# Attention stages of a fused macaron layer: four barriers out, weight splitting moved into the first feed-forward run's drain, keys normalised two tiles ahead

**Profile.** One profiled execution on the slowest core, in us unless ns is written; L12 is line 12 of the kernel. 1 busy time (PEld: TensorE's weight loads), 2 busy tenths in 40 slices (PEclk: granted clock), 3 DMA queues, 4 the chain that ended last, 5 costly groups with the idle time before them and its releaser, 6 DMA issues.

```text
span 5188.9 us, 70844 instructions; the slowest of 8 cores (5173.4 to 5188.9 us)
## 1 busy us (share of the span) xinstructions
PE 4339.3 (84%) x25620; PEld 2437.0 (47%) x25620; DVE 2295.6 (44%) x3480; ACT 2153.4 (42%) x3363; POOL 1367.2 (26%) x1256
## 2 busy tenths in 40 slices
PE   1469999997865777899996777799999469999997
PEld 1446666663332333444443333344444246666663
DVE  4788888870222221122222222122222288888871
ACT  3678888873212221111111222111111278888873
POOL 0026666666000000000000000000000016666667
PEclk9699999998887889999998888999999699999999
DMA  7634444432121110111012111101110434444431
GB/s 244 231 114 144 138 135 139 139 98 73 61 82 61 33 33 25 45 37 37 37 37 93 37 33 33 36 26 37 37 37 33 146 118 132 141 143 135 136 114 53
DMA packets 147405, 449.39 MB, mean 87 GB/s; under 512 B 14425, under 2 KB 47193, under 8 KB 143474
## 3 DMA queue, kind: packets, MB, share of 16 engines
q1 hardware_dynamic: 103730, 386.14, 23.2%
q10 hardware_dynamic: 43328, 58.73, 3.3%
HBM read 352.53 MB, written 92.27 MB: 86 GB/s over the span
## 4 chain that ended last, share of the span: by engine, by line
PE 66%; ACT 11%; DVE 10%; issue 5%; DMA 4%; POOL 3%; ACTq 1%; DVEq 0%; POOLq 0%; SPq 0%
PE pma L585 23%; PE po L585 20%; PE po L559 10%; PE pma L510 10%; POOL c_F_tmp L1369 2%; DVE c_F_y L925 2%; ACT c_F_out L1185 1%; ACT c_F_y L1124 1%; ACT c_F_k L1142 1%; DVE c_F_y L928 1%; ACT c_F_y L1189 1%; DVE pma L877 1%; ACT c_F_abs L1133 1%; POOL c_F_tmp L1371 1%; DVE c_F_ln L910 1%
## 5 line engine op out<-in xcount | busy, mean ns | idle before, releaser
L510 PE MATMUL pma<-c_F_k,c_F_m1T 128*128 128x257 bf16 x8192 | 994.9, 275 | 139.8 <-DVE c_F_y L928 136.4
L559 PE MATMUL po<-c_F_m2T,c_F_k 128*128 128x512 bf16 x4096 | 966.2, 382 | 85.7 <-ACT c_F_out L1185 85.7
L510 PEld LDWEIGHTS pma<-c_F_k,c_F_m1T 128*128 128x128 bf16 x8192 | 795.3, 98 | 358.6 <-issue 166.0
L1369 POOL TENSOR_TENSOR c_F_tmp<-c_F_y,c_F_s2bc 128x512 f32<-128x512 f32 x512 | 652.2, 1274 | 600.3 <-ACT c_F_k L1142 382.6
L1340 POOL TENSOR_TENSOR c_r_x<-c_r_x,c_a_ob 128x1024 f32<-128x1024 f32 x32 | 75.1, 2348 | 2637.3 <-DMA c_r_x<-x1d 2637.3
L559 PEld LDWEIGHTS po<-c_F_m2T,c_F_k 128*128 128x128 bf16 x4096 | 397.4, 98 | 500.5 <-issue 117.4
L925 DVE SCALAR_TENSOR_TENSOR c_F_y<-pma,c_convc,c_F_y 128x512 f32<-128x512 f32 x512 | 383.6, 749 | 187.8 <-ACT c_F_y L1124 187.8
L1124 ACT ACTIVATE c_F_y<-pma,c_convb,c_convc 128x512 f32<-128x512 f32 x512 | 397.7, 777 | 140.1 <-DVE pma L877 103.3
L1371 POOL TENSOR_SCALAR c_F_tmp<-c_F_tmp,c_magic,c_onesc 128x512 f32<-128x512 f32 x512 | 404.3, 790 | 91.1 <-POOL c_F_tmp L1369 89.7
L1189 ACT ACTIVATE c_F_y<-c_F_y 128x512 f32<-128x512 f32 x512 | 321.2, 627 | 240.7 <-DVE c_F_y L928 240.0
L1142 ACT ACTIVATE c_F_k<-c_F_tmp,c_nmagic 128x512 bf16<-128x512 f32 x512 | 364.2, 712 | 111.4 <-POOL c_F_tmp L1371 111.4
(11 more groups left out here) (240 smaller groups left out, 6277.4 us busy)
## 6 DMA issues: line engine op xcount, KB each, us to landing
c_F_m1T<-m1Td SPq DMA_DIRECT2D x256, 512.0 KB, 3.9
c_F_x<-x_in SPq DMA_DIRECT2D x64, 512.0 KB, 4.2
c_F_x<-x2d SPq DMA_DIRECT2D x64, 512.0 KB, 4.3
c_F_xr<-x_in SPq DMA_DIRECT2D x32, 512.0 KB, 6.2
x1d<-c_F_out SPq DMA_DIRECT2D x32, 512.0 KB, 7.0
c_l_x<-x1d SPq DMA_DIRECT2D x32, 512.0 KB, 3.3
c_r_x<-x1d SPq DMA_DIRECT2D x32, 512.0 KB, 3.4
x2d<-c_r_x ACTq DMA_DIRECT2D x32, 512.0 KB, 2.7
```

What stands on the lines that cost most here:

```text
L510: ins = q.e.matmul(pma[G % 2][:, 255 + 257 * h:512 + 257 * h], f_m1T[G // 2 % NM][:, (j % 2 * NDC + dc) * 128:(j % 2 * NDC + dc + 1) * 128 ...
L559: ins = q.e.matmul(po[:, e * 512:(e + 1) * 512].rearrange('p (c n) -> p c n', c=4), f_k2[:, lo:lo + 128], blocks(f_m2T, 4 * e * H + j * 12 ...
L1369: v.tensor_tensor(two(tmp), y, s2, ALU.mult).then_inc(*pool_done.after(run, 'scaled', pair))
```

**Starting point.**

- measured: 5281.62 us, median of 3 (5207.72 to 5364.67)
- profiled execution: 5190.49 us, span 5188.9 us (cores 5173.4 to 5188.9)
- TensorE busy, whole span: 4339.3 us (84%), mean granted clock 0.939 on the slowest core
- VectorE / ScalarE / GpSimd busy: 2295.6 / 2153.4 / 1367.2 us
- TensorE waits before the key transposes, for ScalarE's `l_ln` high part: 272.1 us in 32 waits
- TensorE waits for the split of `Wk` (`p_k`): 40.7 us in one wait
- granted clock, 2150 to 2750 us (rows of sequence 0): 1.00, TensorE busy throughout
- granted clock, 1600 to 1650 us (keys of sequence 0): 0.77, TensorE busy 29.14 of 50 us
- granted clock, 1200 to 1230 us (drain): 0.83, TensorE busy 20.11, GpSimd 27.88 of 30 us

**Reference program.**

```python
def attn(x, Wq, bq, Wk, bk, Wv, bv, Wo, bo):
    Q = x @ Wq + bq;  K = x @ Wk + bk;  V = x @ Wv + bv
    scores = (Q @ K.T) / sqrt(1024)
    return softmax(scores, axis=-1) @ V @ Wo.T + bo

x = x + 0.5 * ffn(layernorm(x))      # first run
x = x + attn(layernorm(x))
x = x + 0.5 * ffn(layernorm(x))      # second run
```

**Patch.** The four inner kinds of barrier go; one stays ahead of the second feed-forward run. SBUF is laid out anew, so that the attention's buffers lie over buffers of the feed-forward run that fall free early. The pieces of `Wo` (m = 0 to 7) and the first half of `Wv` (8 to 11) are loaded and split in the drain, with the transposes of `Wo` and the matmuls of the output bias in it; the rest of `Wv` is loaded after the run's last store. `Wq` and `Wk` are split between the evictions of the first product. The products with the biases `bq` and `bk`, 48 matmuls of 512 columns and 216 of one column, become multiply-adds on VectorE and 11 fp32 matmuls that sum over partitions. In the key stage the norm of tile i+2 is issued during tile i's values, values alternate between two bank pairs (`po`, `pma[0]`), queries use the other pair two blocks per step from step 4 on, and eight remain for the end. The first two key tiles of a sequence are normalised in the stage before. In the row stage a scores group waits for its own bank's exp, not for the last one.

```diff
+DRAIN = NHC * NG
+P_LOAD = [DRAIN + 1] * 2 + [DRAIN + 7 + 4 * m for m in range(6)] + [DRAIN + 36, DRAIN + 37] + [DRAIN + 38] * 2 + [None] * 20
+P_HIGH = [DRAIN + 5 + 4 * m for m in range(8)] + [DRAIN + 38 + m for m in range(4)]
+KEY_AT = 24
...
     def tensor_program(q):
         q.wait_ge(*ld_const.at('all'))
         ffn_matmuls(q, 0)
-        barrier(q, 't', 1)
         product_matmuls(q)
-        barrier(q, 't', 2)
         for s in range(NSEQ):
             key_matmuls(q, s)
-            barrier(q, 't', 3 + 2 * s)
             row_matmuls(q, s)
-            barrier(q, 't', 4 + 2 * s)
+        barrier(q, 't', 1)
         ffn_matmuls(q, 1)
...
+            if run == 0 and G in P_HIGH[0:NDC]:
+                product_transposes(q, P_HIGH.index(G))
+            if run == 0 and G == DRAIN + 41:
+                output_bias(q)
...
+    def v_bank(i):
+
+        return po if i % 2 else pma[0]
...
     def small_products(q):
 
-        q.wait_ge(*act_done.at('p ob'))
+        ones = onesc.to_broadcast([128, 128])
+        q.wait_ge(*act_done.at(0, 'out', 4 * NG - 1))
         for h in range(2):
-            for mc in range(NDC):
-                bias = [b[:, mc:mc + 1].to_broadcast([128, 128]) for b in p_bs['k']]
-                ins = three(q, po[:, h * 512:(h + 1) * 512], bias, cols(p_w['q'], mc * D + h * 512, 512),
-                            mc == 0, mc == NDC - 1)
-        ins.then_inc(*prod_done.after('ub'))
+            q.e.matmul(po[:, h * 512:(h + 1) * 512], ones, p_acc[0][:, h * 512:(h + 1) * 512], start=True, stop=True)
         for dc in range(NDC):
...
+            q.e.matmul(pst[:, dc:dc + 1], p_acc[1][:, dc * 128:(dc + 1) * 128], onesc, start=True, stop=True)
+        q.e.matmul(pst[:, NDC:NDC + 1], ones, p_bb[:, NDC:NDC + 1], start=True, stop=True
+                   ).then_inc(*prod_done.after('small'))
...
     def key_matmuls(q, s):
...
+        def values(i):
+            q.wait_ge(*act_done.at('l T', s, i, 0))
+            q.wait_ge(*vec_done.at('l T', s, i, 1))
+            if i >= 2:
+                q.wait_ge(*vec_done.at('l V', s, i - 2))
...
         for i in range(NKC):
             if i + 1 < NKC:
-                transposes(i + 1)
...
+                key_transposes(q, s, i + 1)
+            values(i)
+            if i >= 4:
+                for n in range(2 * i - 8, 2 * i - 6):
+                    queries(n)
+        for n in range(2 * NKC - 8, 2 * NKC):
+            queries(n)
 
     def row_matmuls(q, s):
         def scores(i, g):
-            if i and g == 0:
-                q.wait_ge(*act_done.at('exp', s, i - 1, NKG - 1))
+            if i:
+                q.wait_ge(*act_done.at('exp', s, i - 1, g))
...
+            if i == NKC and s + 1 < NSEQ:
+                key_transposes(q, s + 1, 0)
             if i:
                 values(i - 1)
...
     def product_scalars(q):
...
+        for n in range(2 * NDC):
+            split_high(q, 2 * NDC + n)
+            product_high(q, n)
...
     def key_scalars(q, s):
...
+        for i in range(NKC):
+            if i + 1 < NKC:
+                key_copy_scalars(q, s, i + 1)
+            if i + 2 < NKC:
+                key_norm_scalars(q, s, i + 2)
             q.wait_ge(*v_done.at(s, i))
-            a.activation(a_V[0][:, i * D:(i + 1) * D], po, ACT.Copy).then_inc(*act_done.after('l V', s, i))
...
+            a.activation(a_V[0][:, i * D:(i + 1) * D], v_bank(i), ACT.Copy).then_inc(*act_done.after('l V', s, i))
+            if i >= 4:
+                for n in range(2 * i - 8, 2 * i - 6):
+                    query(n)
```

More of the change, by code:

```diff
@@ L210, in build @@
     f_m2T = sb.take('F_m2T', NHC * D, BF16)
+    f_k2 = sb.take('F_k2', NK2 * 512, BF16)
+    f_s2bc = [sb.take(f'F_s2bc{i}', TG, F32) for i in range(2)]
+    f_tmp = [sb.take(f'F_tmp{i}', 512, F32) for i in range(2)]
+    f_xr = sb.take('F_xr', D, F32)
+    f_out = sb.take('F_out', D, F32)
     f_y = sb.take('F_y', 2 * NY * 256, F32)
@@ L219, in build @@
     f_k1tm = f_sq.bitcast(BF16)[:, 0:D]
[L220 to L223, removed]
+    f_xe = sb.take('F_xe', D, F32)
+    f_abs = [f_xe[:, i * TG:(i + 1) * TG] for i in range(2)]
+    k1e_at = sb.top
     f_k1e = sb.take('F_k1e', NDC * NE, BF16)
@@ L242, in half_piece @@
         return place[:, n % 2 * 2048:(n % 2 + 1) * 2048]
-    stage()
-    a_ub = sb.take('a_ub', D, F32)
-    a_ob = sb.take('a_ob', D, F32)
+    sb.top = ffn_end
     a_c = sb.take('a_c', NDC, F32)
@@ L273, in build @@
[L273 to L280, removed]
+    p_b = {w: sb.take(f'p_b{w}', NDC, F32) for w in 'qkv'}
+    p_bs = [sb.take(f'p_bs{hl}', NDC, BF16) for hl in 'hl']
@@ new lines, in build, with over @@
+    p_bb = sb.take('p_bb', NDC + 1, F32)
+    sb.top = k1e_at
+    l_st = [sb.take(f'l_st{i}', 8, F32) for i in range(2)]
+    r_st = [sb.take(f'r_st{i}', 16, F32) for i in range(2)]
+    def over(kb, name, n, dtype):
+        sb.top = floor + kb * 1024
+        return sb.take(name, n, dtype)
+    a_m = [over(16 * i, 'a_m' + 'hl'[i], NDC * D, BF16) for i in range(2)]
+    a_vo = [over(32 + 16 * i, 'a_vo' + 'hl'[i], NDC * D, BF16) for i in range(2)]
+    p_acc = [over(4 * i, f'p_acc{i}', D, F32) for i in range(2)]
@@ new lines, in build @@
+    r_P = [over(4 * i, 'r_P' + 'hl'[i], S, BF16) for i in range(2)]
+    r_PT = [over(8 + 4 * i, 'r_PT' + 'hl'[i], S, BF16) for i in range(2)]
+    r_x = [over(16 + 4 * i, f'r_x{i}', D, F32) for i in range(2)]
+    r_q = [[over(32 + 4 * i + 2 * j, f'r_q{i}' + 'hl'[j], D, BF16) for j in range(2)] for i in range(2)]
+    r_e = [over(40 + 8 * i, f'r_e{i}', S, F32) for i in range(2)]
+    a_V = [over((64, 132)[i], 'a_V' + 'hl'[i], NKC * D, BF16) for i in range(2)]
+    a_K = [over((100, 172)[i], 'a_K' + 'hl'[i], NDC * S, BF16) for i in range(2)]
@@ new lines, in build @@
+    p_w = {w: [over(at + 16 * i, f'p_{w}' + 'hl'[i], NDC * D, BF16) for i in range(2)]
+           for w, at in (('k', 64), ('v', 100), ('q', 132), ('o', 172))}
+    a_ob = over(164, 'a_ob', D, F32)
+    a_ub = over(168, 'a_ub', D, F32)
+    p_bo = over(168, 'p_bo', D, F32)
+    p_x = [over(204 + 4 * i, f'p_x{i}', D, F32) for i in range(4)]
+    p_ow = [[over(212 + 4 * i + 2 * j, f'p_ow{i}' + 'hl'[j], D, BF16) for j in range(2)] for i in range(2)]
+    l_x = [over(204 + 4 * i, f'l_x{i}', D, F32) for i in range(2)]
@@ L282, in signal @@
+    l_ln = [over(212 + 2 * i, 'l_ln' + 'hl'[i], D, BF16) for i in range(2)]
+    l_junk = l_ln[1]
+    l_q = [[over(at + 2 * i, f'l_q{at}' + 'hl'[i], 1024, BF16) for i in range(2)] for at in (216, 96)]
     def signal(name):
@@ L394, in ffn_loads @@
                 m1_pair(G // 2 + NM)
+            if run == 0:
+                for m in range(4 * NDC):
+                    if G == P_LOAD[m]:
+                        product_load(q, m)
             if quad(G) and quad(G)[2] == 1:
@@ L445, in key_loads, with product_load @@
-    def key_loads(q, s):
[L446 to L456, removed]
+    def product_load(q, m):
+        if m == 0:
+            q.wait_ge(*vec_done.at(0, 'hs', NG * NHC - 1))
+            for w in 'qkv':
+                q.e.dma_start(out=p_b[w], in_=d_bx[w]).then_inc(*ld_b.after_dma('columns'))
+        if 2 <= m < NDC + 2:
+            q.wait_ge(*vec_done.at('p lo', m - 2))
+        elif m == NDC + 2:
+            q.wait_ge(*at_tr.at(2 * NDC - 1))
+        elif m >= NDC + 4:
+            q.wait_ge(*vec_done.at('p lo', m - 4))
+        i = m % 2 if m < NDC else m % 4
+        w, t = 'ovqk'[m // NDC], m % NDC
+        q.e.dma_start(out=p_x[i], in_=d_wx[w][t * 128:(t + 1) * 128, :]).then_inc(*ld_p[i].after_dma(m))
+        if m == NDC + 3:
+            q.wait_ge(*pool_done.at(0, 'scaled', NG * NHC - 1))
+            q.e.dma_start(out=p_bo[0:1, :], in_=d_bx['o']).then_inc(*ld_b.after_dma('all'))
@@ new lines, in key_load @@
+    def key_load(q, s, i):
+        r = s * S + i * 128
+        if i >= 2 or s:
+            q.wait_ge(*vec_done.at('l r', *((s, i - 2) if i >= 2 else (s - 1, i + 14))))
+        else:
+            q.wait_ge(*vec_done.at('p lo', 4 * NDC - 2 + i))
+        q.e.dma_start(out=l_x[i % 2], in_=d_x1[r:r + 128, :]).then_inc(*ld_l[i % 2].after_dma(s, i))
+    def key_loads(q, s):
+        if s == 0:
+            for m in range(4 * NDC):
+                if P_LOAD[m] is None:
+                    product_load(q, m)
+            for i in range(NKC):
+                key_load(q, s, i)
+            return
+        q.wait_ge(*sc_done.at(s - 1, NKC - 1, NKG - 1))
+        q.wait_ge(*vec_done.at('r lo', s - 1, NKC - 1))
+        q.wait_ge(*st_mv.at('m'))
+        for hl in range(2):
+            q.e.dma_start(out=a_vo[hl], in_=d_vo[hl]).then_inc(*ld_vo.after_dma(s))
+        for i in range(2, 4):
+            key_load(q, s, i)
+        q.wait_ge(*pv_done.at(s - 1, NKC - 1))
+        q.wait_ge(*st_x[(NKC - 1) % 2].at('a', s - 1, NKC - 1))
+        q.wait_ge(*st_x[(NKC - 2) % 2].at('a', s - 1, NKC - 2))
+        for hl in range(2):
+            q.e.dma_start(out=a_m[hl], in_=d_m[hl]).then_inc(*ld_mv.after_dma(s))
```

(223 more changed lines are left out.)

291 lines of the change are left out of this document (102 added, 189 removed).

**After the run.** The edit saved 9.4% of the run time.

The change takes the kernel to 4720.92 us; against the runs of the kernel before on the same chip the ratio is 0.9058 (95% interval 0.9008 to 0.9108). The profiled execution took 4720.33 us, its span 4718.8 us, where 5188.9 us stood before: 470.1 us less. TensorE's busy time fell by only 107.9 us (4339.3 to 4231.4), its share of the span rose from 84% to 90%, and the mean granted clock of the slowest core from 0.939 to 0.973.

The account below looks back on a forecast made before the run. TensorE was taken to set the end in the attention, with gaps in product and key stages. Savings of 121 + 142 + 140 + 38 = 441 us, from between the median 5281.6 and the quickest time, gave 4805 us, range 4715 to 4900.

Parts of the forecast that it names:

- The key stage: Key stages: 497 us to become 355 in sequence 0, saving 142 us, and 140 us saved in sequence 1.
- the stalls: First steps of a key stage: normalisation, now parallel to values, should fit in them but for a microsecond or two.
- The product stage: Last feed-forward matmul to first values matmul: 332 us to become about 211 us, a saving of 121.
- Between the sequences: From 2812.3 to 2852.7 us: the store, barrier, reload and first norms go, 38 us of 40.
- The row stages: Attention's row stages, TensorE busy throughout at a granted clock of 1.00: should keep their times.
- The total: Whole kernel: savings of 121 + 142 + 140 + 38 = 441 us, likeliest time 4805 us.
- a base set too high: Whole kernel's starting time: the median of 5281.6 us would give 4841 us, the quickest time 4767 us; likeliest put at 4805.
- The rival: Attention's roughly 2300 us: granted clock falls to 0.78 once TensorE hardly pauses, about 5480 us; chance of slower 0.01.

**Why the prediction was right.**

**The main cause.** The larger part of the gain is the order of work on ScalarE and VectorE in the key stages. In the kernel before, ScalarE and VectorE met the eviction of a tile's values ahead of the next tile's norm in their programs, and the values were what TensorE was still making; so the norm could not start until TensorE had finished, and TensorE then waited for it: 272.1 us in 32 waits. With that order put back alone in the changed kernel (and the queries back in sets of eight) the time rose from 4720.9 to 5000.8 us, 280 of the 470 us. With the norm alone moved back behind the eviction, and the queries left spread, it was 4794 us, 73 more: from the fifth tile on two query blocks then cover the norm. With the norm moved ahead alone in the kernel before, all barriers and sets of eight kept, the profiled 5190.5 us fell to 4957.9 us, and the 63.0 us of these waits that stayed all stood at the start of a key stage. The Trainium skill, in TensorE: Matmul & The Clock Gate, section "Architectural detail: the array is 16× 32×32, not 1× 128×128", calls the queues of ScalarE and VectorE strict first-in first-out. The trace agrees: ScalarE sat idle for 11.81 us, until 1641.7 us, ahead of an eviction, while the input of the next norm had been loaded by 1613 us.

**The key stage: right in kind, undersized.** For a key stage of some 495 us the prediction took 352 us of undisturbed TensorE work and 3 us of stalls in the first steps, and so a saving of 142 and 140 us. Measured were 344.0 us in both sequences, savings of 152.8 and 149.9 us. The terms that were off: values took 10.3 to 10.4 us and not 10.5, transposes 0.9 us for each of the 15 tiles left in the stage, some 14 us and not 18, and the stalls did not come: the norm was done and ScalarE idle for 3.70 us before the values ended.

**The product stage: right to a microsecond by luck, with terms that cancel.** For the stretch from the old end of the drain to the first values 211 us were forecast and 211.5 measured. The drain became 17.9 us longer, not 13, of which the bias matmuls alone took 10.3; the gap for the store and the rest of `Wv` was 18.8 us, not 22; small products and evictions cost about 6 us, not 7. Of the parts run apart, the splits of `Wq` and `Wk` between the evictions are the largest in this stage: with them put behind the evictions the kernel took 4774.7 us, 54 more, and TensorE waited 47.6 us in one wait.

**Between the sequences: right.** The store, the barrier, the reload and the first norms were to go, 38 of 40 us; 39.4 went.

**The row stages: a term left out.** They were taken as unchanged and became 2.3 and 5.3 us shorter. Their first scores no longer follow a pause (23.06 us for the four groups of sequence 0 before, four times 5.18 after), and the wait of the second row's scores for the exp fell from 6.0 to 4.0 us. In sequence 0 the transposes of the next sequence's first key tile, 1.9 us, came in.

**The total: 441 us forecast, 470.1 measured, and a base set too high.** The measured 4720.9 us lie 84 under the likeliest 4805. Of this 29 us are the terms above. The other 55 come from the base, the time that the saving is taken from: 4805 plus 441 is 5246 us, chosen between the median and the quickest of the runs of before (5281.6 and 5207.7), while the profiled execution, from which every term was read, took 5190.5 us. From that execution the sum would have given 4749.5 us, 29 above the measured time. As it stood, the time fell 6 us above the lower end of the range (4715 to 4900), so the range held only just.

**The rival did not come.** The strongest way to end slower was to be a lower clock under unbroken work, at about 5480 us. In the profiled execution, from 1277.0 us to the end of the last row stage at 3584.6 us, TensorE was busy for 2262.6 of 2306.7 us, at a granted clock of 1.00 (2.4 GHz) in both key stages; before, with its pauses, the key stage had 0.88. There the clock was low around pauses and not in unbroken work: with the old order put back, 48 matmuls behind a pause of 9.3 us took 11.37 us at a granted clock of 0.92, and without a pause 10.3 us at 1.00. At the upper level a query matmul of 512 columns took 41.45 / 192 = 0.216 us. The Trainium skill, in TensorE: Matmul & The Clock Gate, section "Wait — 56ns, not 53.3ns?", gives 215.7 ns from start to start for back-to-back matmuls of this size at that clock, and the trace agrees.

**What was not the cause.** The barriers: four of the five put back alone cost 60 us (4780.7 us), with the first two norms of each sequence still ahead of them. The second pair of value banks: without it the kernel took 4738.6 us, 18 more. What remains of the 470 us after these parts (280, 60, 54 and 18, which may overlap) is read from the traces alone and was not run apart: the first two norms of each sequence done a stage earlier (some 37 us, the difference between the pauses ahead of the key stages before and with the barriers put back), the work moved into the drain with the barrier ahead of the products, and the bias sums on VectorE, which cut the small products from 18.0 to 3.6 us.

**What to carry to other kernels.**

On an engine that works in program order, look at what stands ahead of the work that TensorE will need next: an eviction that waits for matmuls still running holds back everything behind it, and moving one block ahead of it gave half of this gain with no other change. Barriers look costly, but count the store and load that each exposes: here 9 to 21 us apiece where the next stage's first tiles were prepared ahead of them, far less than the order inside the stages. A wait that is covered twice (here by the norm's place and by query blocks between values) can stay hidden when one cover is taken away, and a second buffer paid here only where no other work lay between.

**What the runs showed that was not expected.**

The cost of a pause in the clock was larger than the prediction took it: in the key stage of sequence 0 the matmuls (with one more tile's transposes in the change) kept TensorE busy for 377.2 us before and 342.4 us after, so 35 of the 152.8 us saved are not waits but faster matmuls, where the forecast of 352 us had 25. The eight transposes of a tile took 1.01 us behind a pause and 0.45 us without.
